# Two more conditions on GpSimd's gathers of the experts' results

### Which function is being tuned?

```python
# layer 1: each token goes to its best two experts, comb holds the two shares
out = jnp.einsum('ebsd,bse->bsd', eo, comb)
x = x + jnp.tanh(g_ffn[1]) * out

# layer 2 cross-attention, on the normed x and the context
q = (x @ Wq).reshape(B, L, H, hd).transpose(0, 2, 1, 3)
kv = (ctx @ Wkv).reshape(B, Lc, 2, H, hd).transpose(2, 0, 3, 1, 4)
k, v = (kv[0], kv[1])
q = _rmsnorm(q, q_gamma)
k = _rmsnorm(k, k_gamma)

# layer 3 cross-attention: its keys and values depend on the context alone
K = jnp.einsum('btd,ed->bte', key, Wk)
V = jnp.einsum('btd,ed->bte', value, Wv)
```

### What does the change do?

At the first gather of each block from block 2 on, GpSimd also waits until ScalarE has kept the turned tiles (`kept`) and the later layer's values (`vl_kept`) of the block two in front of it.

```diff
             for n in range(NT):
                 if n >= R:
                     pool.wait_ge(added, n - R + 1)
+                b, i = divmod(n, TB)
+                if b >= 2 and i == 0:
+                    pool.wait_ge(kept, b - 1)
+                    pool.wait_ge(vl_kept, b - 1)
                 pool.wait_ge(load_step, n + 1)
                 pool.tensor_tensor(for_load[:], zero[:], zero[:], ALU.add).then_inc(load_step, 1)
```

### What did one profiled run look like?

How to read it: one execution, slowest core, us unless ns; L and a number is a source line. 1 busy time by engine, 2 the same in 40 slices (tenths; PEclk the granted TensorE clock), 3 DMA queues, 4 the chain that set the end, 5 groups by cost and what they waited for, 6 DMA issues and landing times. The chain is left out here.

```text
span 1423.1 us, 26009 instructions
## 1 busy us (share of the span) xinstructions
PE 1112.0 (78%) x9096; PEld 809.8 (57%) x9096; DVE 894.6 (63%) x1829; ACT 777.2 (55%) x1506; POOL 875.9 (62%) x1253
## 2 busy tenths in 40 slices
PE   5682497999627999766588858779998795999993
PEld 5331385676526999555466636646666563666662
DVE  6789966999271111255699968868887487344331
ACT  3378466888534545445588866547776552233220
POOL 5200036998306555387599969748886565688875
PEclk9696698999758999988899989989999797999997
DMA  3000001110026888311111000011110213455542
GB/s 116 9 0 0 0 1 55 38 38 19 5 67 200 245 238 227 104 51 47 51 41 37 20 18 1 0 37 37 37 38 2 80 38 112 93 108 102 107 88 22
DMA packets 62165, 90.01 MB, mean 63 GB/s; under 512 B 10507, under 2 KB 33686, under 8 KB 61782
## 3 DMA queue, kind: packets, MB, share of 16 engines
q1 hardware_dynamic: 46230, 70.13, 15.8%
q0 software_dynamic: 15808, 18.24, 7.6%
HBM read 57.02 MB, written 16.12 MB: 51 GB/s over the span
## 5 line engine op out<-in xcount | busy, mean ns | idle before, releaser
L1694 PE MATMUL ps<-topk_up_sb,topk_wu 128*128 128x512 f32 x256 | 121.6, 612 | 0.8 <-DVE topk_rank_a L1800 0.8
L147 POOL TENSOR_SCALAR sb_stage<-sb_x,l0f_rstd,l0f_shift 128x128 f32<-128x128 f32 x48 | 24.4, 521 | 147.7 <-DVE l0f_shift L134 147.4
L1495 POOL DMA_INDIRECT out<-topk_shared,l3f_route_slots x64 | 102.4, 1601 | 20.4 <-issue 14.6
L1582 ACT ACTIVATE topk_ga<-ps 128x512 f32<-128x512 f32 x64 | 38.5, 601 | 124.6 <-PE ps L1694 124.6
L2171 ACT ACTIVATE l1f_g_h<-ps,l1f_g_wd 128x256 f32<-128x256 f32 x156 | 63.3, 474 | 72.7 <-DMA l1f_g_wd<-l1f_W 50.9
L2201 DVE TENSOR_TENSOR l1f_g_y<-ps,l1f_g_wd 128x256 f32<-128x256 f32 x39 | 16.5, 424 | 135.1 <-PE ps L2144 135.1
L1838 DVE TENSOR_TENSOR sb_xnT<-topk_ga,ps 128x512 f32<-128x512 f32 x64 | 44.0, 687 | 89.8 <-ACT topk_ga L1582 87.7
L2080 POOL DMA_INDIRECT l1f_g_xg<-l1f_rows,l1f_route_slots x78 | 75.0, 962 | 17.7 <-issue 12.5
L2135 PE MATMUL ps<-l1f_g_xgT,l1f_g_wu 128*128 128x256 f32 x312 | 76.0, 387 | 1.3 <-ACT l1f_g_xgT L2163 0.9
L2144 PE MATMUL ps<-l1f_g_wd,l1f_g_h 128*128 128x128 f32 x624 | 75.9, 275 | 0.0
L1491 POOL DMA_INDIRECT topk_xg<-l3f_rows,l3f_route_slots x64 | 63.3, 989 | 19.7 <-issue 17.4
(11 more groups left out here) (530 smaller groups left out, 3478.2 us busy)
## 6 DMA issues: line engine op xcount, KB each, us to landing
l1f_g_wd<-l1f_W SPq DMA_DIRECT2D x39, 322.0 KB, 3.9
l1f_g_wu<-l1f_W SPq DMA_DIRECT2D x39, 256.0 KB, 3.6
topk_wu<-l3f_W SPq DMA_DIRECT2D x16, 512.0 KB, 3.9
l1f_y_rows<-l1f_g_y SPq DMA_DIRECT2D x39, 128.0 KB, 3.8
topk_wd<-l3f_W SPq DMA_DIRECT2D x16, 256.0 KB
l1x_vrows<-sb_l0f_up SPq DMA_DIRECT2D x16, 154.0 KB
l2x_vrows<-l2x_vall SPq DMA_DIRECT2D x16, 154.0 KB
l3x_vrows<-l3x_vall SPq DMA_DIRECT2D x16, 154.0 KB
```

The lines of the kernel that those rows point to most:

```text
L1495: pool.indirect_dma_start(out=out_rows, out_offset=spot(g, i), in_=y[g % 2][:, i, :], in_offset=None, compute_op=ALU.add).then_inc(y_added ...
L1694: ins = pe.matmul(ps[:, 2 * (c % 2) + i, :], wu[g % W][:, (i * CX + c) * P:(i * CX + c + 1) * P], xgT[g % 2][:], start=True, stop=True)
```

### How fast was the old version?

| what | value |
| --- | --- |
| median of three runs | 1424.27 us |
| the profiled execution's own time | 1424.75 us |
| its span in the profile | 1423.1 us |
| POOL busy in the span | 875.9 us (62%) |
| the 64 gathers of L2255, busy | 61.4 us, 960 ns each |
| POOL idle before them | 14.8 us, most of it issue |
| first and last gather start | 588.2 and 670.5 us |

### Faster or slower?

Slower: a run takes 0.97% more time than it did.

The changed kernel takes 1438.23 us (median of ten runs, 1435.71 to 1441.43 us) against 1424.44 us of the kernel before on the same chip: a ratio of 1.0097, with a 95% interval of 1.0085 to 1.011, or 13.8 us more. The profiled execution took 1441.41 us with a span of 1439.7 us, so it is one of the slower ones of this kernel, while that of the kernel before was near its median.

What follows compares the result with a forecast made beforehand. The prediction took GpSimd's gathers to set the stage's pace. Stalls of 2.8, 3.5 and 4.9 us made 11.2 us; less about 0.7 us, +10.5 us gave 1434.8 us, range 1431 to 1437.5 us.

Steps and rivals of the forecast that it cites:

- the bare stalls: GpSimd's late starts ahead of blocks 2, 4 and 6: 2.8, 3.5 and 4.9 us, together 11.2 us.
- a catching-up: ScalarE's copies by the last block: block 4's copy was unusually late, so about 0.7 us comes off the 11.2 us.
- even blocks stall and odd ones don't: GpSimd's block starts: even blocks wait for ScalarE's copies; odd ones find their condition about met, paying some tenths at most.
- every stall carries the later copies along with it: ScalarE's copies hang on their own block's gathers, so stalls move them: block 4 3.5 us more, block 6 4.9 us more.
- the stall of block 2: GpSimd's start of block 2, waiting for block 0's copy at 611.63 us: 2.8 us late.
- a stall ends when the copy ends: GpSimd ahead of blocks 2, 4 and 6: stalls counted only up to ScalarE's copy, 2.8, 3.5 and 4.9 us.
- the strongest way to no loss: Pauses relieve TensorE, VectorE and ScalarE, so copies come 3 to 4 us sooner: about 1425.5 us; chance of same time 0.04.

### Why was the prediction wrong?

The main cause was forecast as it came. GpSimd's gathers of the experts' rows set the pace of this stage, and the wait for ScalarE's copy of the later layer's values, of the block two in front, stops them ahead of blocks 2, 4 and 6, for 4.23, 4.01 and 4.92 us: 13.2 us of the 14.8 us that the stage lost in the profiled execution, where the medians differ by 13.8 us. With that one wait taken out again and the other left in, the kernel took 1424.8 us beside 1426.0 us of the kernel before. With idle matmuls that load TensorE so heavily that it, and not the gathers, set the pace, the same waits stopped GpSimd for 38.8 us and cost nothing clear of noise: 1475.7 us with them, 1476.9 us without.

The size was forecast as +10.5 us, 1434.8 us with a range of 1431 to 1437.5 us, and 1438.2 us lies just outside. What failed are terms of the sum beside the bare stalls: it put the pick-up and restart of GpSimd after a stall at nothing, where they took 1.9 us in the three; it read the release of the first stall, block 0's copy, from one trace, which made that stall 1.2 us too short; and it took 0.7 us off for a catching-up that did not come, where the end of the stage took 1.0 us more. Below, a block's chain is the time from the end of its last gather to the end of ScalarE's copy of its later values, and the turn is TensorE's four transposes, its first work for a block. Point by point:

- That even blocks stall and odd ones don't: right. Blocks 3, 5 and 7 began 0.02 to 0.03 us after the last gather of the block ahead of them.
- That every stall carries the later copies along with it: right. Block 4's stall is the chain of block 2, 14.01 us, less the 10.54 us of block 3's gathers, 3.47 us; the forecast said 3.5 us, from the trace before. Block 6's comes from block 4's chain, 4.68 us; the forecast said 4.9 us.
- That the stall of block 2 is 2.8 us: too small, it was 4.23 us. Block 0's copy came 24.3 us after the first gather, not 23.4 us, and the two blocks' gathers took 0.26 us less. Block 0's copy hangs on the stage's opening work with the keys, on TensorE and ScalarE, which ended 0.9 us later against the gathers. The first rows of TensorE in the stage, before and after, show where most of it went; both come after the same pause:

```profile
587.54 0.83 PE L2263 MATMUL ps<-sb_ctxT,sb_wstat 128*128 128x352 f32 x2 [3.43 <-PEq L63]
...
589.98 1.51 PE L2267 MATMUL ps<-sb_ctxT,sb_wstat 128*128 128x352 f32 x2 [3.43 <-PEq L63]
```

  The granted clock was still 0.90 in the first case (587.5 to 589.2 us) and 0.50 in the second (589.9 to 592.0 us). Six traces have block 0's copy between 22.6 and 25.5 us after the first gather, so the term is good to a microsecond or two only.
- That a stall ends when the copy ends: wrong. A stall has a price of its own, which the sum put at nothing, and this is the largest term that is missing. GpSimd went on 0.25, 0.53 and 0.23 us after the copies, and its first gather after a stall waited 0.45 us in issue instead of 0.15 us: 1.0 and 0.9 us over the three, 1.9 us together.
- "I take off about 0.7 us, because block 4's copy was unusually late and ScalarE would have caught up by the last block": this step failed too. In the profiled execution nothing was caught up. Block 4's chain took 15.0 us again, and block 6 waits for just that chain. At the end of the stage it went the other way: from the last gather's start to the next stage it took 17.95 us instead of 16.96 us. In the kernel before, TensorE turned the last block in 0.66 us, after 2.65 us of idle time; in the changed kernel it had idled 3.57 us, the turn took 0.97 us and the query's matmuls 2.07 us instead of 1.16 us. The two turns:

```profile
678.70 0.66 PE L2289 MATMUL ps<-sb_ident,l2x_c_xn 128*128 128x128 f32 x4 [2.65 <-ACT l2x_c_xn L2366]
...
694.66 0.97 PE L2293 MATMUL ps<-sb_ident,l2x_c_xn 128*128 128x128 f32 x4 [3.57 <-ACT l2x_c_xn L2370]
```

  Both sizes are partly chance of the execution. Without idle work, block 4's chain took 14.0 us in the kernel that keeps only the wait for the turned tile, and 12.3 us in the one that has both waits, but ahead of block 6 alone; and the end of the stage took 17.6 us in the first of these, which has no stall at all.

Together, for the stage of the profiled execution: stalls 13.2 us, issue behind them 0.9 us, a gain of 0.3 us in the spacing of the gathers, and 1.0 us at the end, 14.8 us. The stalls forecast, before the 0.7 us were taken off, are 11.2 us. To them come the restarts (1.9 us), block 0 (1.2 us) and the end of the stage (1.0 us), less 0.2 us by which the chains of blocks 2 and 4 were shorter and the 0.3 us of spacing: 14.8 us again. The medians differ by 13.8 us, a microsecond less than this one execution.

Under the chains, block 0's copy and the end of the stage lies the clock of TensorE. The timeline of PE of the changed kernel has its rows of two chains, of block 4, which come after 8.2 us of idle time, and of block 5, after 2.6 us:

```profile
658.48 1.11 PE L2293 MATMUL ps<-sb_ident,l2x_c_xn 128*128 128x128 f32 x4 [8.24 <-ACT l2x_c_xn L2370]
659.39 1.06 PE L2309 MATMUL ps<-sb_ident,l2x_c_qn 128*128 128x128 f32 x4
660.24 1.92 PE L2285 MATMUL ps<-sb_wstat,sb_ctxT 128*77 128x128 f32 x8
661.95 1.38 PE L2318 MATMUL ps<-sb_ctxT,l3x_w 128*128 128x352 f32 x2
663.12 1.55 PE L2301 MATMUL ps<-sb_wstat,sb_xnT 128*128 128x128 f32 x8
664.51 1.04 PE L2325 MATMUL ps<-l3x_w,sb_ctxT 128*77 128x128 f32 x8
...
668.78 0.66 PE L2293 MATMUL ps<-sb_ident,l2x_c_xn 128*128 128x128 f32 x4 [2.64 <-ACT l2x_c_xn L2370]
669.27 0.60 PE L2309 MATMUL ps<-sb_ident,l2x_c_qn 128*128 128x128 f32 x4
669.71 1.04 PE L2285 MATMUL ps<-sb_wstat,sb_ctxT 128*77 128x128 f32 x8
670.58 0.76 PE L2318 MATMUL ps<-sb_ctxT,l3x_w 128*128 128x352 f32 x2
671.18 1.05 PE L2301 MATMUL ps<-sb_wstat,sb_xnT 128*128 128x128 f32 x8
672.07 1.04 PE L2325 MATMUL ps<-l3x_w,sb_ctxT 128*77 128x128 f32 x8
```

The windows of 4 us of the same kernel (us, then busy us and instructions of PE, PEld, DVE, ACT and POOL, the granted TensorE clock, DMA share, GB/s) give the clock over these rows and ahead of them:

```profile
654.00:658.00 4.00, 0.00 (x0) 0.00 (x0) 3.93 (x17) 1.86 (x6) 3.21 (x5) 0.50 0.19 49
658.00:662.00 4.00, 3.52 (x17) 3.52 (x18) 0.85 (x3) 1.03 (x3) 3.06 (x4) 0.50 0.18 49
662.00:666.00 4.00, 4.00 (x21) 3.08 (x20) 2.77 (x14) 2.23 (x5) 0.00 (x0) 0.73 0.06 16
666.00:670.00 4.00, 1.36 (x12) 1.22 (x12) 2.16 (x6) 2.95 (x8) 2.48 (x5) 1.00 0.06 16
670.00:674.00 4.00, 3.70 (x27) 2.92 (x25) 0.70 (x2) 2.61 (x6) 3.23 (x5) 1.00 0.20 53
```

TensorE had idled; it was granted half its clock, 1.2 GHz, and got the full 2.4 GHz back only when the chain was nearly through. From the turn to the copy's end block 4 took 7.9 us and block 5 took 5.1 us. With idle matmuls that filled much of TensorE's pauses, but within its free time, the chains of blocks 2 and 4 fell to 12.7 and 12.2 us, the stalls behind them from 8.9 to 4.7 us in sum (the first stall, which the idle work doesn't reach, took 5.2 us there), and the change cost 9.2 us (1435.0 us beside 1425.8 us) instead of 13.8 us. The same idle matmuls did not move the kernel before: 1425.5 us. So an estimate from the medians is that about a third of the loss is the lower clock within the chain that GpSimd was now made to wait for. Its size is rough, as the two costs are 6.4 to 13.5 us and 12.1 to 15.7 us by their intervals; that the stalls shrink with the chains is what the traces show. On such a clock the Trainium skill, "TensorE: Matmul & The Clock Gate", section "Part 1: The HAM clock gate", says that the lower clock is the default, that activity releases it, and that the monitor runs free of the kernel, so that the moment of the switch varies from run to run. The traces agree, with 0.50 granted after the idle stretch, and with chains of block 4 of 15.3, 15.0, 14.0 and 12.3 us in the traces of four kernels without idle work; that of 14.0 us had its turn at the upper clock, and the clock fell behind it.

The forecast named, as the strongest way to no loss, that pauses would shorten the chain by 3 to 4 us. The chain can be 3 us shorter, but the pauses did nothing for it where they were profiled: blocks 2 and 4 took 14.0 and 15.0 us, and 13.9 and 15.3 us in the kernel before.

How often the pauses themselves bring the lower clock about stays open. The kernel before has chains at the lower clock too, and with the waits ahead of block 6 alone the kernel took 1428.2 us, with single runs from 1422.3 to 1433.2 us and a stall of 2.2 us in the one profiled.

### What carries over to other kernels?

A wait costs what remains between the moment its engine arrives and the moment it is released, but only on the engine that sets the pace: lay the release times of the old trace over the arrival times, carry each stall forward through the chains that hang on it, and add the pick-up and restart of the engine, here about 0.6 us for each stall. Where the chain that releases it runs through TensorE in a stage that doesn't fill it, the chain's length is a range and not a number: take it from several blocks at either clock (12.2 to 15.3 us here) before a sum of tenths is built on it, and don't subtract one late block as an accident, since it can come as late again.

### What I had not expected of the hardware

- A pause of GpSimd between its gathers costs more than the pause: 0.23 to 0.53 us from the end of the releasing copy to its next instruction, and 0.45 us of issue ahead of the first gather instead of 0.15 us.
- TensorE's clock switched from block to block in one stage, ahead of any stall, with turns of 1.12, 0.66, 1.12, 0.66 and 1.12 us in a row (in the kernel with the waits ahead of block 6 alone).
- A matmul of 128x512 in f32, the idle work, took 0.87 us at the upper clock (granted 1.00), and stands in the trace as two rows; I had counted one row.
- In the stage's opening, after the same pause of 3.43 us, the first matmul for the keys took 0.83 us in the trace before and 1.51 us in the trace after, at granted clocks of 0.90 and 0.50.
